# Attention and a routed expert layer on one core: values projected once per token, router logits as extra columns, x turned a step sooner

## The diff under test

Values are projected once for each of the four blocks of 128 tokens, with the eight router columns beside the 128 value columns, and ScalarE copies them to the units that hold the token, in three parts. The product with Wo gets eight more columns as well (Wo times the router weights, made once at the start). VectorE adds the two sets of columns with the bias term, takes off the mean times the router's column sums, and uses the result as logits without the factor of the standard deviation, which comes in at the gates. The transposes of x1, their copy and the logit matmuls go. x is turned at turn 7 of the step before, and its copy ends that step on ScalarE. The two banks become one tile, used in four quarters. The last two units change places.

```diff
-UNITS = [(0, 64), (128, 192), (256, 320), (384, 448), (32, 96), (288, 352), (160, 416)]
+UNITS = [(0, 64), (128, 192), (256, 320), (384, 448), (32, 96), (160, 416), (288, 352)]
...
-        bank = [ctx.enter_context(nc.psum_tensor(f"bank{i}", [P, 512], F32)) for i in range(2)]
+        both = ctx.enter_context(nc.psum_tensor("both", [P, 2, 512], F32))
+        bank = [both[:, i, :] for i in range(2)]
+        quarter_ps = both[:, :, :].rearrange("p b (h c) -> p (b h) c", h=2)
...
+        def residual_ps(k):
+
+            if there(k + 1):
+                return [(quarter_ps[:, :, 0:WIDE], 0, TT)]
+            return [(bank[0][:, 0:3 * WIDE].rearrange("p (t c) -> p t c", c=WIDE), 0, 3),
+                    (o_ps[:, HALF:HALF + WIDE].unsqueeze(1), 3, TT)]
...
-                sp.dma_start(rw_sb[:, :], rw_t).then_inc(rw_in, 16)
+                sp.dma_start(w_v[:, DM:WIDE], rw_t).then_inc(rw_in, 16)
+                sp.dma_start(b_oc[:, :], bo.rearrange("(p a) -> p a", a=1)).then_inc(rw_in, 16)
...
-                def v_copy(k, par, n):
-                    u0, u1 = ((0, 4), (4, NU))[n]
-                    act.wait_ge(v_ps, 2 * k + n + 1)
-
-                    after(act, pv_done, NU * (k - 1))
-                    for a in range(2):
-                        rows = slice(64 * a, 64 * a + 64)
-                        last = act.copy(v_sb[rows, par, u0:u1, :, a, 0:D],
-                                        bank[n][rows, 0:(u1 - u0) * P].rearrange("p (u h d) -> p u h d", h=H, d=D))
-                    last.then_inc(v_copied, 1)
-
-                def x1_copy(k, par):
-
-                    act.wait_ge(x1t_ps, k + 1)
-                    act.copy(x1t_sb[:, :], bank[1 if there(k + 1) else 0][:, :]).then_inc(x1t_ready, 1)
+                def values_of(par, units, quarter, a, src, tiles, rows=32):
+
+                    dst = slice(32 * quarter, 32 * quarter + rows)
+                    return act.copy(v_sb[dst, par, units, :, a, 0:D],
+                                    quarter_ps[32 * src:32 * src + rows, tiles, 0:P].rearrange("p t (h d) -> p t h d", d=D))
+
+                def v_copy(k, par, part):
+
+                    if part == 0:
+                        act.wait_ge(v_ps, k + 1)
+
+                        after(act, pv_done, NU * (k - 1))
+                        act.copy(x_logit[:, k % 2, :, :], quarter_ps[:, :, DM:WIDE])
+                        for a in range(2):
+                            values_of(par, slice(0, TT), 2 * a, a, 2 * a, slice(0, TT), 64)
+                    elif part == 1:
+                        for quarter in range(2):
+                            values_of(par, slice(TT, NU), quarter, 0, quarter + 1, slice(0, 3))
+                    else:
+                        values_of(par, slice(4, 7, 2), 2, 1, 3, slice(0, 3, 2))
+                        values_of(par, slice(4, 7, 2), 3, 1, 0, slice(1, 4, 2))
+                        values_of(par, slice(5, 6), 2, 1, 1, slice(3, 4))
+                        values_of(par, slice(5, 6), 3, 1, 2, slice(3, 4)).then_inc(v_copied, 1)
+
+                def router_sums():
+
+                    act.wait_ge(r_ps, 1)
+                    act.copy(w_o[:, DM:WIDE], o_ps[:, 0:E])
+                    act.copy(r_sums[:, :, :].rearrange("p a e -> p (a e)"), o_ps[:, E:3 * E]).then_inc(r_ready, 1)
...
-                        if u == 0 and there(i + 2):
-                            xt_copy(i + 2, par)
+                        if u == 0 and first:
+                            xt_copy(2, 0)
                         if u == 1 and there(i + 2):
                             qk_copy(i + 2)
-                        if u == 2 and there(i + 1):
-                            v_copy(i + 1, 1 - par, 0)
+                        if 2 <= u < 5 and there(i + 1):
+                            v_copy(i + 1, 1 - par, u - 2)
                         if u == 3 and there(i + 2):
                             scratch_free(act, i + 2)
                             store_half(act, i + 2, par, 1, range(2, C))
-                        if u == (2 if last else 3) and not first:
-                            x1_copy(i - 1, 1 - par)
                         if u == 5 and 4 <= i < 4 + E:
                             weights_high(i - 4)
                         if u == 5 and last:
                             act.wait_ge(w_low, E)
                             act.wait_ge(tables, 1)
                             weights_in(0, expert_of(0))
-                    if there(i + 1):
-                        v_copy(i + 1, 1 - par, 1)
+                    if there(i + 3):
+                        xt_copy(i + 3, 1 - par)
...
-                    dve.tensor_tensor(res[:, :, :], bank[0][:, :].rearrange("p (t d) -> p t d", t=TT), xb_sb[:, par, :, :],
-                                      ALU.add).then_inc(res_done, 1)
+                    for ps, t0, t1 in residual_ps(k):
+                        dve.tensor_tensor(sum_logit[:, t0:t1, :], ps[:, :, DM:WIDE], x_logit[:, par, t0:t1, :], ALU.add)
+                        last = dve.tensor_tensor(res[:, t0:t1, :], ps[:, :, 0:DM], xb_sb[:, par, t0:t1, :], ALU.add)
+                    last.then_inc(res_done, 1)
...
+                    if k == 0:
+                        dve.wait_ge(r_ready, 1)
+                        settle(dve)
+                    dve.tensor_tensor(mean_logit[:, :, :], mean_var[:, :, 0:1].to_broadcast([P, TT, E]),
+                                      r_sums[:, 0:1, :].to_broadcast([P, TT, E]), ALU.mult)
+                    link(dve.tensor_tensor(sum_logit[:, :, :], sum_logit[:, :, :],
+                                           r_sums[:, 1:2, :].to_broadcast([P, TT, E]), ALU.add), k, 1)
+                    link(dve.tensor_tensor(logit[:, :, :], sum_logit[:, :, :], mean_logit[:, :, :], ALU.subtract), k, 2)
                     for t in range(TT):
                         last = dve.max(top[:, t, :], logit[:, t, :])
-                    link(last, k, 2)
-                    dve.tensor_scalar(neg_top[:, :].rearrange("p (t c) -> p t c", t=TT), top[:, :, 0:TOP], -1.0, None,
-                                      ALU.mult).then_inc(neg_done, 1)
+                    link(last, k, 3)
+                    dve.scalar_tensor_tensor(out=neg_top[:, :].rearrange("p (t c) -> p t c", t=TT), in0=top[:, :, 0:TOP],
+                                             scalar=-1.0, in1=rstd[:, :].unsqueeze(2).to_broadcast([P, TT, TOP]),
+                                             op0=ALU.mult, op1=ALU.mult).then_inc(neg_done, 1)
...
                 def turn_x(k, par):
                     pe.wait_ge(x_in, 16 * (k + 1))
 
-                    after(pe, qk_copied, 2 * k)
-                    after(pe, v_copied, 2 * (k - 1))
+                    if k == 1:
+                        pe.wait_ge(qk_copied, 2)
+                    elif k >= 2:
+                        pe.wait_ge(v_copied, k - 1)
                     for t in range(TT):
                         last = pe.transpose(bank[1][:, t * P:(t + 1) * P], x_sb[:, par, t, :], ident[:, :])
                     last.then_inc(xt_ps, 1)
...
-                def turn_x1(k, par):
-                    pe.wait_ge(x1_done, k + 1)
-
-                    if there(k + 3):
-                        pe.wait_ge(qk_copied, 2 * (k + 4))
-                    else:
-                        pe.wait_ge(v_copied, min(2 * (k + 2), 2 * STEPS))
-                    for t in range(TT):
-                        last = pe.transpose(bank[1 if there(k + 1) else 0][:, t * P:(t + 1) * P],
-                                            rows_sb[:, k % 2, 0, t, 0:DM], ident[:, :])
-                    last.then_inc(x1t_ps, 1)
-
-                def logits(k):
-                    pe.wait_ge(x1t_ready, k + 1)
-                    for t in range(TT):
-                        for quarter in range(4):
-                            rows = slice(32 * quarter, 32 * quarter + 32)
-                            last = pe.matmul(bank[1 if there(k + 1) else 0][rows, t * E:(t + 1) * E],
-                                             x1t_sb[:, t * P + 32 * quarter:t * P + 32 * quarter + 32], rw_sb[:, :],
-                                             start=True, stop=True)
-                    last.then_inc(logit_ps, 1)
+                def router_products():
+
+                    pe.wait_ge(rw_in, 32)
+                    pe.wait_ge(wo_turned, 1)
+                    pe.wait_ge(sums_made, 2)
+                    for n, part in enumerate((0, 2, 1)):
+                        last = pe.matmul(o_ps[:, n * E:(n + 1) * E], ctxt_sb[:, part * P:(part + 1) * P], w_v[:, DM:WIDE],
+                                         start=True, stop=True)
+                    last.then_inc(r_ps, 1)
...
-                def project_v(k, par, n):
-                    if n == 1 and not (isinstance(k, int) and k < 2):
-
-                        pe.wait_ge(chain, LINKS * (k - 2) + 1)
-                    if isinstance(k, int) and k == STEPS - 1:
-
-                        if n == 0:
```

(132 more changed lines are left out.)

28 lines of the change are left out of this document (13 added, 15 removed).

## The program it belongs to

```python
# x: (32, 256, 128) f32; 16 heads of 8; windows of 64 tokens every 32 tokens; 8 experts, 2 chosen, hidden 256
def attention(x):                                   # layer one
    q, k, v = heads(x @ Wq + bq), heads(x @ Wk + bk), heads(x @ Wv + bv)
    idx = starts[:, None] + arange(64)              # 7 windows, starts 0, 32, ..., 192
    scores = einsum('bhnqd,bhnkd->bhnqk', q[:, :, idx], k[:, :, idx]) / sqrt(8) + pos_bias
    ow = einsum('bhnqk,bhnkd->bhnqd', softmax(scores), v[:, :, idx])
    merged = zeros.at[:, :, idx.reshape(-1)].add(ow)            # overlapping windows are added
    merged at the last 64 tokens += the same for those tokens   # the tail, again the seventh window
    return (merged / counts) @ Wo + bo              # counts: how often each token was covered
def ffn(x):                                         # layer two
    logits = x @ router_w.T
    vals, idx = top_k(logits, 2);  g = sigmoid(vals);  g = g / (g.sum(-1) + 1e-10)
    return sum over e of g_e[:, None] * ((silu(x @ w_gate[e]) * (x @ w_up[e])) @ w_down[e])
x = layernorm(x + attention(x))
x = layernorm(x + ffn(x))
```

## Where the time went without the edit

| | |
|---|---|
| time, median of 3 | 836.22 us |
| the profiled execution's own time | 833.72 us |
| its span (first to last instruction) | 831.6 us |
| mean granted TensorE clock | 0.909 |
| busy in the span: TensorE, VectorE, ScalarE, GpSimd | 666.6, 502.6, 364.1, 435.1 us |
| 200 to 300 us: TensorE, VectorE, ScalarE, GpSimd busy | 94.2, 73.4, 44.8, 53.6 us |
| 300 to 400 us: TensorE busy, granted clock | 95.2 us, 0.93 |
| 600 to 700 us (expert stage): TensorE busy, granted clock | 78.8 us, 0.88 |
| queries of three successive steps projected, start | 246.52, 274.78, 303.06 us |
| TensorE's wait for `blocks` from scratch, 200 to 460 us | 0.2 us, once |

### Profiler output for the unedited kernel

How to read it: one execution, slowest core, us unless ns; L and a number is a source line. 1 busy time by engine, 2 the same in 40 slices (tenths; PEclk the granted TensorE clock), 3 DMA queues, 4 the chain that set the end, 5 groups by cost and what they waited for, 6 DMA issues and landing times.

```text
span 831.6 us, 33526 instructions
## 1 busy us (share of the span) xinstructions
PE 666.6 (80%) x13466; PEld 524.3 (63%) x13466; DVE 502.6 (60%) x1622; ACT 364.1 (44%) x544; POOL 435.1 (52%) x486
## 2 busy tenths in 40 slices
PE   4499999999999998999999888867687788878300
PEld 1366666666666666667666657867677788877300
DVE  6647767676687785677667753546344445444274
ACT  2144434444444542454443435534344445545165
POOL 6622256546546653554654554555555555555475
PEclk9899999999999997999999977988888989999855
DMA  6883454564455445246444030322233222321294
GB/s 166 235 265 118 119 151 129 125 182 128 126 140 158 148 123 155 93 131 172 135 124 123 27 83 27 117 69 71 74 103 87 74 71 75 87 73 53 82 404 155
DMA packets 83577, 103.54 MB, mean 125 GB/s; under 512 B 15489, under 2 KB 70145, under 8 KB 83425
## 3 DMA queue, kind: packets, MB, share of 16 engines
q1 hardware_dynamic: 67008, 70.20, 30.2%
q0 software_dynamic: 8640, 17.84, 6.7%
q10 hardware_dynamic: 7776, 13.37, 4.4%
HBM read 60.12 MB, written 40.79 MB: 121 GB/s over the span
## 4 chain that ended last, share of the span: by engine, by line
PE 53%; issue 14%; DVE 14%; another core or an unknown queue 6%; POOL 3%; ACT 3%; DMA 3%; SPq 1%; ACTq 1%; DVEq 0%; POOLq 0%
PE o_ps L1374 5%; PE score_ps L1316 4%; PE ctx_ps L1388 4%; PE scoret_ps L1334 4%; PE score_ps L1327 3%; PE bank L1243 3%; DVE neg_max L853 3%; PE o_ps L1498 3%; PE bank L1301 3%; PE o_ps L1368 3%; PE scoret_ps L1351 2%; PE ctx_ps L1498 2%; PE scoret_ps L1316 2%; PE bank L1402 2%
## 5 line engine op out<-in xcount | busy, mean ns | idle before, releaser
L304 POOL DMA_INDIRECT slots<-rows_sb,slot_at x128 | 127.4, 995 | 147.0 <-PE o_ps L1374 82.0
L569 POOL DMA_INDIRECT results<-scaled_sb,result_at x142 | 136.5, 961 | 120.8 <-DVE scaled_sb L1127 85.0
L853 DVE TENSOR_REDUCE neg_max<-score_ps 128x16 f32<-128x1024 f32 x109 | 132.7, 1218 | 77.6 <-PE score_ps L1316 76.2
L729 ACT ACTIVATE prob<-scoret_ps 128x1024 f32<-128x1024 f32 x109 | 111.7, 1025 | 132.6 <-PE scoret_ps L1316 126.2
L1374 PE MATMUL o_ps<-v_sb,prob 128*64 128x18 f32 x2048 | 76.1, 214 | 4.5 <-issue 4.5
L1374 PEld LDWEIGHTS o_ps<-v_sb,prob 128*64 128x64 f32 x2048 | 72.1, 145 | 5.6 <-issue 5.4
L765 ACT CAST w_slot<-wgu_sb 128x1024 fp32r x71 | 75.0, 1056 | 0.3 <-issue 0.3
L1388 PE MATMUL ctx_ps<-diag,o_sb 128*64 128x64 f32 x896 | 57.8, 240 | 14.9 <-DVE o_sb L868 10.3
L1334 PE MATMUL scoret_ps<-bias_hl,fold 128*128 128x512 f16 x218 | 67.0, 389 | 0.0
L1498 PE MATMUL o_ps<-wd_sb,h_sb 128*128 x288 | 44.3, 303 | 25.0 <-DVE h_sb L1116 25.0
L1388 PEld LDWEIGHTS ctx_ps<-diag,o_sb 128*64 128x64 f32 x896 | 40.8, 141 | 35.4 <-issue 28.7
(11 more groups left out here) (188 smaller groups left out, 1598.9 us busy)
## 6 DMA issues: line engine op xcount, KB each, us to landing
stack<-scratch SPq DMA_DIRECT2D x32, 512.0 KB
blocks<-scratch SPq DMA_DIRECT2D x126, 128.0 KB
scratch<-qk_hl SPq DMA_DIRECT2D x92, 128.0 KB
xin<-slots SPq DMA_DIRECT2D x71, 130.0 KB
blocks<-results ACTq DMA_DIRECT2D x16, 512.0 KB, 9.6
scratch<-qk_hl ACTq DMA_DIRECT2D x36, 128.0 KB
x_sb<-in_x SPq DMA_DIRECT2D x16, 256.0 KB
out<-y_sb SPq DMA_DIRECT2D x16, 256.0 KB, 3.0
```

Source lines behind the costliest of these rows:

```text
L304: nc.gpsimd.indirect_dma_start(slots, bass.IndirectOffsetOnAxis(ap=slot_at[:, k % 2, n:n + 1], axis=0), rows_sb[:, k % 2, n // TT, n % TT, ...
L569: pool.indirect_dma_start(results, bass.IndirectOffsetOnAxis(ap=result_at[s % RBUF][:, t:t + 1], axis=0), scaled_sb[:, s % RBUF, t, :], No ...
L729: act.activation(prob[:, (par + u) % 2, :], turned_scores(i, u)[:, :, :].rearrange("p b c -> p (b c)"), ACT.Exp).then_inc(exp_done, 1)
L853: dve.tensor_reduce(neg_max[:, par, :, v, :], ps[:, :, :].rearrange("p b (h k) -> p b h k", k=W), AX_X, ALU.max, negate=True).then_inc(max ...
```

## Measured

Change in run time: +0.69%.

The changed kernel took 838.07 us, the median of 42 runs (831.58 to 847.6), against 834.81 us for the kernel before in the same calls (42 runs). The ratio is 1.0069, with a 95% interval of 1.0047 to 1.0092: about 0.7% slower, where 829 us and a gain had been forecast. The profiled execution took 844.67 us, 6.6 us above the median, so its parts are compared by steps at full clock and not by its span. Medians are over all executions of a kernel and ratios over those within 1.5% of its fastest, so the two can differ.

A forecast was written before the change was run, and what follows sets the result against it. TensorE was taken to bound the attention steps; of 2.0 us freed a step (30 us over 15 steps), the loop through DRAM would leave 0.5 us, 7 us in all: 829 us, range 811 to 843.

The forecast's parts named there:

- What TensorE is freed of: Attention steps: value products 1.0 us, turning x1 0.64, logits 0.47, less 0.1 for the output product: 2.0 us a step.
- something else would hold the step: Attention steps: the loop through DRAM would hold them, so only 0.5 us of the 2.0 us a step is saved.
- the loop of queries and keys through DRAM: Queries and keys are stored, then return as blocks for the scores; said to fill the step but for 0.5 to 1.5 us.
- The sum: Projection to scores 20.2 us, plus scores to next projection 8.0 us: 28.2 us, taken as the whole step.
- value copies ahead of ScalarE's stores lengthen the loop: ScalarE makes two more value copies, 0.5 us each, ahead of its stores; could lengthen the loop by up to 1 us.
- the 0.45 for faster: Whole kernel: chance 0.45 of being faster by over 1%, against 0.41 for within 1% and 0.14 for slower.
- The way to slower that was named: Late stores and the wait for x lengthen the loop 1 us beyond its slack: +15 us, 851 us; slower 0.14.

## Looking back

### Why the prediction was wrong

- **The main cause.** The change takes 1.9 us of work a step from TensorE, and TensorE waits it away. With 1.7 us of idle products a step put back into the changed kernel it took 835.86 us, against 838.07 us without them: TensorE's work no longer sets the attention step. (Not wholly: full-clock steps grew from 28.8 to 29.2 us, while the clock over the runs was higher, 0.908 instead of 0.8995.) What it waits for first is VectorE. In eight of 13 steps the four operations that normalise x1 run while GpSimd splits the new queries and keys, take 3.6 to 3.8 us instead of mostly 2.4, and hold up the next maximum, for which TensorE stands 1.3 us or more. With idle products in both, the kernel took 826.23 us when the normalisation was moved past GpSimd's split and the stores and the load of x were issued sooner, and 835.86 us with the changed kernel's order, at one clock (0.907 and 0.908). The sooner stores and load alone left the full-clock step where it was (28.83 us for 28.82), which points to the normalisation; it was not moved alone with the holes filled, so its own share is not shown.

- **What TensorE is freed of: right.** The forecast was 2.0 us a step, from the busy times of the value products, the transposes of x1 and the logits. From start to start in the timelines these groups, with the output product, took 0.99 + 1.09 + 0.49 + 0.40 + 1.00 = 3.97 us before and 1.03 + 1.03 = 2.06 us after, 1.9 us less. TensorE's busy time in full-clock steps fell by less, from 27.0 to 25.7 us; why the two measures differ is not shown.

- **That something else would hold the step: right; which one: the step that failed.** The forecast named the loop of queries and keys through DRAM and gave it 0.5 to 1.5 us of slack, of which 0.5 us a step would be saved. Nothing was saved. The loop was called full because 20.2 us from projection to scores and 8.0 us from those to the next projection make 28.2 us, one step. But these two stretches lie end to end between two successive projections, so they make one step whatever holds it, and say nothing of slack. The wait that grew was for VectorE: 8.2 us between 200 and 460 us, against 0.3 us for the blocks and 0.3 us for x. The sum had no term for VectorE or GpSimd. The waits of the kernel before showed one sign, VectorE's maximum waited for once, 0.3 us; but the decisive row was the normalisation's length. Its operations take 0.33 us at their shortest and 1.325 us at their longest, and GpSimd's cast began only 0.43 us behind their start. With x turned in the step before, queries and keys are projected 0.4 us sooner behind the output product (3.24 us instead of 3.63), and GpSimd's cast moved from 5.61 to 5.21 us behind it, while the normalisation stayed at 5.15 and 5.17 us. That made the collision whole.

- **That value copies ahead of ScalarE's stores lengthen the loop: the delay is there, its cause was another.** The stores start 11.65 us behind the output product instead of 11.0, and the last store of either queue ends 13.6 us behind it instead of 12.6 in the steps compared (up to 1 us was forecast). With the stores issued ahead of the second part of the copies they still started at 11.65 us; with the normalisation moved they started at 10.6 us, on either side of the copies. So it is the wait for VectorE that makes them late, through ScalarE's exp, and not the copies. With those stores issued ahead and x loaded 7 us sooner, the ratio was 1.0038 (1.0001 to 1.0075), hardly different from 1.0069. The loop is close behind VectorE all the same: in a step whose normalisation took only 2.50 us, TensorE waited 0.33 us for blocks and 0.15 us for x, and the step was 28.51 us. That the loop alone would have kept 28.3 us is not shown.

- **The clock, which the forecast did not count against a saving.** When the normalisation was moved to where its operations take 342 ns, and the loads were sooner, four steps at full clock took 27.7 to 28.4 us, against 28.8 us in the changed kernel. But ten of twelve steps then had two waits for later maxima, mostly 0.77 and 1.14 us, 4 to 5 us apart; in eight of the ten TensorE's granted clock fell to 0.50 after them, the step took 30.5 to 33.5 us, and the kernel gained nothing (844.66 us, clock 0.877). In the changed kernel's steps from 222 to 424 us five single waits of 1.3 to 1.6 us were followed by no fall. Idle products in just the two holes kept the clock at 0.907 and gave 826.23 us, ratio 0.9927. The two levels seen, 0.50 and 1.00, are 1.2 and 2.4 GHz. The Trainium skill, "TensorE: Matmul & The Clock Gate", section "What's actually happening", says that the slow level is the default and that activity releases the engine from it. By that rule, the trace agrees: work without use raised the clock and lowered the time.

- **Why slower at all, and not just the same.** Full-clock steps of the profiled runs average 28.8 us in the changed kernel (eight steps) and 28.7 us before (nine), 0.1 us that gives 1.5 us of the 0.7% (5.8 us). The clock over the runs was 0.8995 against 0.909. Yet the run with idle work had its clock back at 0.908 and was still at 1.0052, though its own full-clock steps were longer (29.2 us), so how much the low clock costs is not shown. This part of the 0.7% stays open, and so do the waits without an event, which grew almost as much as those for VectorE (from 1.4 to 7.2 us between 200 and 460 us).

- **The range and the rival.** The measured 838 us lay between the forecast 811 and 843 us; that was luck of a wide range and not of the mechanism. It was the likeliest time, 829 us, and the 0.45 for faster that leaned on a saving. The way to slower that was named, 851 us by late stores and a late x, was the wrong mechanism too.

### What to carry to other kernels

Before pricing work taken off the busiest engine, list the next engine's operations that the freed time will be spent waiting for, and how their lengths vary: an operation whose longest time is four times its shortest (1.325 and 0.33 us here) is a collision waiting for a shift of half a microsecond. A change that lets one engine start sooner moves what it collides with; look at what GpSimd and VectorE run at the same time. And a tight TensorE schedule whose holes grow can lose the clock: filling holes with idle products is a cheap test of whether the work or the clock sets the time, if the length of full-clock steps is read beside the total. And two times that lie end to end between one event and its next occurrence always make the whole step; slack is read from a wait.

### What the runs showed of the hardware

- The same 128 x 128 f32 operation of VectorE (a tensor_scalar from SBUF to SBUF) took 0.33 us alone and up to 1.325 us beside GpSimd's casts and subtractions (0.61 and 1.16 us each); four of them took 1.12, 2.40 or 3.77 us as the cast began 0.98, 0.43 or 0.04 us behind their start. Moved past GpSimd's split, all 64 took 336 to 478 ns (median 342 ns) in the kernel that took 826.23 us. The Trainium skill, "SBUF — State Buffer", section "SBUF: two separate sides", says that VectorE and GpSimd share a pair of ports, which a GpSimd instruction, or one of VectorE in a two-port mode or with two inputs in SBUF, holds to its end while the other engine's waits. The lengths here agree with that; no run here shows which mode the operation ran in.
- With the normalisation moved and no idle work, TensorE was busy 0.68, 0.18 and 0.74 us of three successive microseconds, and then its granted clock fell to 0.50 while it was busy without a break. Of ten steps with the same two waits eight had such a fall. The kernel before has one too: behind a hole of 1.13 us at 319 us its clock was low for about 14 us, and that step took 34.36 us at 0.83.
- Of TensorE's gaps that no event explains ("issue"), those in the products with the values of the first three units (o_ps<-v_sb,prob, L1383, L1368 before) rose from 1.4 to 7.2 us in 260 us. They stayed with idle work alone (7.3 us) and fell to 2.9 us when the normalisation was moved and the holes filled. With the normalisation moved alone such gaps stood at the scores instead (6.1 us). What the engine waited for is open.
